# Expert tiles of a mixture of experts: TensorE's loop written out as straight code, with another order of the products

### What is the reference?

```python
x = x + _L0_xattn_ref(_layernorm(x), ctx_1024, ctx_1024, ...)
x = x + _L0_ffn_ref(_layernorm(x), L0_ffn_router_w, L0_ffn_w1, L0_ffn_w2)
...
def _L0_ffn_ref(x, router_w, w1, w2):      # E = 8 experts, D = 256, H = 1024
    probs = softmax(xf @ router_w.T)
    topv, topi = top_k(probs, 2)
    topv = topv / (topv.sum(axis=-1, keepdims=True) + 1e-09)
    cw = (one_hot(topi, e) * topv[..., None]).sum(axis=1)
    h = gelu(einsum('td,edh->teh', xf, w1), approximate=False)
    y = einsum('teh,ehd->ted', h, w2)
    out = einsum('te,ted->td', cw, y)
```

### Which lines change?

TensorE's program of the stage no longer has a loop: all 39 tiles are written out in straight code. The 39 reads of `tile_expert` stand in front of the first transposes, and their results are kept in 39 registers. `up(3)` now stands ahead of `down(0)`. The other engines keep their programs and their loops.

```diff
-                def step(k, more):
+                def place(k):
+
                     expert = pe.value_load(G["tile_expert"][0:1, ds(k, 1)], min_val=0, max_val=E - 1)
-                    at = pe.snap(expert * (8 * HID))
+                    return pe.snap(expert * (8 * HID))
+
+                def step(k, at, more):
                     W = G["experts"]
...
                     up(0)
                     up(1)
                     up(2)
+                    up(3)
                     down(0)
-                    up(3)
                     down(1)
                     if more:
                         transpose(k + 1)
                     down(2)
                     down(3)
 
+                at = [place(k) for k in range(ET)]
                 transpose(0)
-                tiles(pe, step)
+                for k in range(ET):
+                    step(k, at[k], k + 1 < ET)
```

### Where does the old version spend its time?

How to read it: one execution, slowest core, us unless ns; L and a number is a source line. 1 busy time by engine, 2 the same in 40 slices (tenths; PEclk the granted TensorE clock), 3 DMA queues, 4 the chain that set the end, 5 groups by cost and what they waited for, 6 DMA issues and landing times. The chain is left out here.

```text
span 1221.4 us, 25745 instructions
## 1 busy us (share of the span) xinstructions
PE 1010.5 (83%) x8252; PEld 673.6 (55%) x8253; DVE 764.1 (63%) x1779; ACT 538.8 (44%) x882; POOL 449.6 (37%) x502
## 2 busy tenths in 40 slices
PE   5589988889770289999999999999657888885996
PEld 3334444444440278888888888888513443442553
DVE  5777899988868834444444444444488888725552
ACT  3657666665631333333333332333125555552663
POOL 2287686766510032333322122122164444003441
PEclk9668899988965589999999999999859999997998
DMA  5122222322262311111111111112242222000112
GB/s 162 37 69 65 72 84 68 92 76 80 67 186 79 103 39 46 52 48 38 52 52 36 50 52 39 47 52 48 77 128 78 66 66 61 1 1 1 36 51 54
DMA packets 80423, 76.61 MB, mean 63 GB/s; under 512 B 28462, under 2 KB 73377, under 8 KB 80353
## 3 DMA queue, kind: packets, MB, share of 16 engines
q1 hardware_dynamic: 73536, 57.10, 15.9%
q0 software_dynamic: 6816, 18.62, 5.9%
HBM read 52.41 MB, written 23.25 MB: 62 GB/s over the span
## 5 line engine op out<-in xcount | busy, mean ns | idle before, releaser
L1293 DVE CAST hh_e<-h_e 128x512 f16<-128x512 f32 x156 | 66.3, 425 | 240.1 <-ACT h_e L1271 151.2
L1225 PE MATMUL up_ps<-xT_e,experts 128*128 128x256 f16 x624 | 171.1, 274 | 8.1 <-issue 6.6
L1226 PE MATMUL up_ps<-xT_e,experts 128*128 128x256 f16 x624 | 170.7, 274 | 0.0
L1227 PE MATMUL up_ps<-xT_e,experts 128*128 128x256 f16 x624 | 170.7, 274 | 0.0
L1240 PE MATMUL y_ps<-experts,hh_e 128*128 x624 | 170.4, 273 | 0.0
L1239 PE MATMUL y_ps<-experts,hh_e 128*128 x624 | 170.2, 273 | 0.2
L1241 PE MATMUL y_ps<-experts,hh_e 128*128 x624 | 170.1, 273 | 0.0
L1271 ACT ACTIVATE h_e<-up_ps 128x512 f32<-128x512 f32 x156 | 93.1, 597 | 173.3 <-PE up_ps L1227 173.3
L578 POOL TENSOR_TENSOR bd<-keys,blocks 128x616 f16<-128x616 f16 x128 | 159.5, 1268 | 1.5 <-PE s_ps L649 1.5
L1166 POOL COPY idx_e<-token 128x2 int32 (+1 forms) x39 | 25.4, 652 | 321.2 <-PE xT_ps_e L1210 264.6
L1295 DVE TENSOR_TENSOR hh_e<-h_e,hh_e 128x512 f16<-128x512 f32 x156 | 108.1, 693 | 5.4
(11 more groups left out here) (266 smaller groups left out, 2105.0 us busy)
## 6 DMA issues: line engine op xcount, KB each, us to landing
experts<-in_L_ffn_w SPq DMA_DIRECT2D x22, 512.0 KB, 4.1
y_scratch<-y_e SPq DMA_DIRECT2D x39, 256.0 KB, 3.0
experts<-in_x SPq DMA_DIRECT2D x256, 32.0 KB, 1.8
w_r<-in_L_ffn_w SPq DMA_DIRECT2D x10, 512.0 KB, 3.8
x_scratch<-experts SPq DMA_DIRECT2D x32, 128.0 KB, 1.8
xh_scratch<-experts SPq DMA_DIRECT2D x32, 128.0 KB, 1.9
x_a<-x_scratch SPq DMA_DIRECT2D x32, 128.0 KB
out<-out_f SPq DMA_DIRECT2D x128, 32.0 KB, 1.6
```

The costliest lines, as they stand in the source:

```text
L1225: mm(out, w[0], xT[0][:, c, :], start=c == 0, stop=False)
L1226: mm(out, w[0], xT[1][:, c, :], start=False, stop=False)
L1227: last = mm(out, w[1], xT[0][:, c, :], start=False, stop=c == DC - 1)
L1293: nc.vector.tensor_copy(hh[0][:, q % 2, :], h[:, q % 2, :]).then_inc(hhi_ok, 1)
```

### What were the times without the change?

| What | Value |
|---|---|
| median of three runs | 1227.99 us (1223.5 to 1234.78) |
| the profiled execution's own time | 1223.24 us |
| its span in the profile | 1221.4 us |
| TensorE matmul busy over the span | 1010.5 us (83%), 8252 instructions |
| VectorE, ScalarE, GpSimd busy | 764.1, 538.8, 449.6 us |
| cast of a quarter, VectorE (L1293) | 425 ns each, 156 of them |
| low part of a quarter, VectorE (L1295) | 693 ns each, 156 of them |
| first copy of indices of the expert stage, GpSimd (L1166) | at 424.62 us |
| first and last transposes of the stage, TensorE (L1210) | start at 429.6 and 860.3 us |
| instruction queues (q8, q14) | 71 packets, 0.89 MB |

### What did the forecast say?

The prediction took TensorE to bound the expert stage and summed 1228 - 12.6 (loop's turn and reads between tiles) + 2 (reads ahead) to about 1217 us, 8 times in 10 between 1209 and 1228.

### Did it help?

Run time went up by 0.93%.

| What | Before | After |
|---|---|---|
| median of 17 runs each | 1223.76 us | 1235.03 us |
| ratio, 95% interval | | 1.0093 [1.0065, 1.012] |
| span of the profiled execution | 1221.4 us | 1230.7 us |
| packets and MB of instructions (q8 and q14) | 71, 0.89 | 107, 1.48 |

Ratios leave out the executions more than 1.5% above the fastest of the same kernel; the medians have all.

What follows compares the result with a forecast made beforehand.

Steps and rivals of the forecast that it cites:

- What bounds the stage: Expert stage: TensorE bounds it, busy 39.28 of 40 us, so only what it issues or must wait for counts.
- The loop's turn: Between tiles: straight code saves 37 x 0.31 us of branch, reads ahead 38 x 0.03 us, 12.6 us together.
- The reads ahead of the first tile: Before the first transposes: 39 reads, free up to 0.13 us each under TensorE's idle time, put at 2 us.
- Code fetch: Straight code: some 40 further instruction packets each 0.7 us late add 28 us, giving 1245 us; slower by over 1%: 0.09.
- The new order at no cost: Splits awaiting a freed buffer: `down(2)` now hangs on `down(0)`, but 1.75 us against 1.56 leaves 0.19 us slack.
- Everything behind the stage shifts with its end: After the expert stage: all later work moves with the stage's end, with no further term in the sum.

### Why was the prediction wrong?

Forecast were 1217 us and a gain of about 11 us; the kernel became 11.3 us slower (1223.76 to 1235.03 us, ratio 1.0093 [1.0065, 1.012]).

- **What bounds the stage: right.** TensorE was named as the only engine that counts. It was busy in 39.28 of 40 us before and in 40.00 after, and all that its stream lost or gained moved the stage's end.
- **The loop's turn, put at 12.6 us (0.31 us a tile for the branch, 0.03 for what is left of the read): the sum right, its division not.** The period of a tile fell from 11.31 to 10.92 us, 14.6 us over 37 tiles. With only the order changed and the loop kept the period was 11.26 us, so 0.35 us a tile, 12.8 us, come from the straight code and 0.05 from the order, which had been given nothing. Moving the reads ahead gave none of it: with straight code and each read in its tile the step from tile to tile was 0.11 us as well.
- **The reads ahead of the first tile, put at 2 us: the step that failed, and the main cause of the slowdown.** 39 reads took 25.7 us in front of the first transposes, 0.66 us each, and only the 5.0 us in which TensorE waited for the gather anyway hid any of it: 20.7 us were added. With 39 such reads put in front of the old loop, and nothing else changed, TensorE's first transposes came 25.68 us after GpSimd's first copy of the stage again, and the time rose by 2.1% [1.4%, 2.7%]; with 16 reads ahead they came after 10.65 us; with each read back in its tile the wait shrank to that for the gather, 7.3 us, the period stayed 10.92 us, and the kernel was faster than before, 0.9953 [0.992, 0.9985].
- **Why that step failed.** The price of a read was taken from a place where it is hidden: ahead of the last tile of the kernel before, a read made the step from tile to tile 0.14 us instead of 0.11, and this was read as 0.03 us left of it. Even the 0.03 us are not the read's alone, as the loop's last compare-and-branch, which does not turn back any more, stands there too: in TensorE's row of the kernel before it is the last one, at 862.0 us, and the shortest, 83 ns.

```profile
L1155 PEldq COMPARE_BRANCH  x37: 83/215/240, 454.8 to 862.0; - x37
```

What counts more is that between matmuls the instruction stream runs ahead of the array. With four reads at each tile's head the step became 1.88 us, 1.77 over the pitch, against 4 x 0.66 = 2.64: so some 0.87 us are hidden there, and a single read disappears. In front of the first tile TensorE has nothing left to do, and each read is paid, but for the wait for the gather. The 0.13 us up to which reads would have been free was worked out; that they might cost five times as much was not weighed. The Trainium skill states how such hiding comes about (Advanced Engine Details and Errata, Sequencer Loop): the sequencer pushes engine instructions into a queue and executes control instructions itself; the trace agrees, by the 0.11 and the 1.88 us. The Trainium skill also gives a floor of about 600 ns for a `tensor_load` (DMA: Bandwidth & Descriptors, Latency and other measured facts). The trace does not agree: the load took 0.30 us here (median of 39), and the 0.66 us are those of load, register operation, bounds check and what lies between them.
- **Code fetch, the way named for a slower end: not what happened.** The straight code brought 36 more packets of instructions (71 to 107), but TensorE had no idle time inside the stage, and with the same straight code and the reads in their tiles it waited 7.3 us in front of the first transposes, as long as before the change.
- **The new order at no cost, by a slack of 0.19 us at `down(2)` and `down(3)`: right, though the size of the slack was not measured.** No wait for a split shows inside the stage; in the last tile, where no transposes stand between, the split came 0.25 us late before and after (0.36 us from start to start instead of 0.11). The timeline of the changed kernel has it here:

```profile
872.66 0.27 PE L1244 MATMUL y_ps<-experts,hh_e 128*128 x1
873.02 0.28 PE L1242 MATMUL y_ps<-experts,hh_e 128*128 x1
```

- **"Everything behind the stage shifts with its end": only in part.** The stage grew by 6.2 us (20.7 in, 14.6 out). The rest, about 5 us at the median, goes with more time at the lower TensorE clock (1.2 instead of 2.4 GHz) behind the stage: 87.2 us in the profiled execution against 58.1 before, at 0.3 us each. That the clock costs this much is shown; that the change makes it so is not, since variants with and without the loop had it in differing amounts, and nothing behind the stage was edited.

### What carries over to other kernels?

A read of a register from SBUF costs 0.66 us of TensorE's instruction stream here, and nothing at all while matmuls are queued ahead of it. Leave such reads where the array has work, one at a time, and don't gather them at a place where the engine starts from empty; writing the loop out was worth 0.35 us a tile here, and gained only with the reads left inside or with 16 of the 39 ahead. A price read from a place where something may be hidden is a lower bound: ask what the same instruction costs where nothing covers it.

### What did the runs show of the hardware?

- TensorE's stream takes 0.66 us for each read from SBUF into a register with what belongs to it (25.68 us for 39, 10.65 us for 16), with no overlap of one read with the next. The load itself is 0.30 us of that, the operation on registers 0.15, the bounds check 0.02, the rest gaps between them.
- Between matmuls of 0.11 us pitch about 0.87 us of such work are hidden.
- A turn of the loop with a read beside it costs TensorE 0.35 us a tile beyond straight code with the read. Whether a turn without a read would cost anything, no run shows.
- The part behind the expert stage, which no variant changed, differed by 13 us between the profiled executions, with the time at the lower of TensorE's two clock levels, 53.4 to 97.6 us of it. A gain or loss of under 1% in such a kernel is read from the stage in the trace, as the time of the whole mixes it with this.
